# Expert stage of a fused block: unrolled tiles become a loop on every engine, and the slices of w1 come by DMA

**Trace summary.** The page is one execution under the profiler, slowest core; times in us unless marked ns, Lnnn a source line. Parts: engine busy times, 40 slices in busy tenths (PEclk is TensorE's granted clock), DMA queues, the critical chain, the costliest instruction groups (busy, mean ns, idle before and its releaser), DMA issues. The chain is left out here.

```text
span 1707.6 us, 30017 instructions
## 1 busy us (share of the span) xinstructions
PE 1325.9 (78%) x8976; PEld 1163.6 (68%) x8976; DVE 1174.4 (69%) x4084; ACT 947.1 (55%) x2055; POOL 864.1 (51%) x872
## 2 busy tenths in 40 slices
PE   2289899899998989989897329999999999622332
PEld 2278777777777877778776229999899999622222
DVE  7458888888888888888877426666666666445554
ACT  0266676766666667676664047677677677311111
POOL 2223666666666566666665525666666666600000
PEclk7599999999999999999997559999999999855555
DMA  9517222222222222222211454554454554289997
GB/s 351 203 44 159 75 94 74 93 90 76 94 78 88 88 79 93 67 97 93 76 66 67 123 131 144 170 171 158 165 169 159 170 167 161 107 321 329 328 323 273
DMA packets 117820, 248.10 MB, mean 145 GB/s; under 512 B 40480, under 2 KB 54048, under 8 KB 113440
## 3 DMA queue, kind: packets, MB, share of 16 engines
q1 hardware_dynamic: 82848, 157.82, 30.3%
q0 software_dynamic: 26112, 71.60, 11.2%
q10 hardware_dynamic: 8704, 16.78, 2.5%
HBM read 132.57 MB, written 113.57 MB: 144 GB/s over the span
## 5 line engine op out<-in xcount | busy, mean ns | idle before, releaser
L1433 POOL DMA_INDIRECT answers<-yy,dest_i x288 | 300.8, 1044 | 182.3 <-DVE yy L1574 84.9
L1270 POOL DMA_INDIRECT sent<-tn,slot_s x256 | 257.9, 1008 | 126.6 <-issue 66.8
L1655 PE MATMUL m_bank<-ident,tot 128*128 128x128 f32 x256 | 63.0, 428 | 159.6 <-DVE tot L1640 159.6
L1523 ACT ACTIVATE hid<-m_bank,b1s 128x512 f32<-128x512 f32 x144 | 99.0, 687 | 135.6 <-issue 82.9
L1655 PEld LDWEIGHTS m_bank<-ident,tot 128*128 128x128 f32 x256 | 50.2, 224 | 172.1 <-DVE tot L1640 172.1
L1482 PE MATMUL s_bank<-w2h,hh 128*128 x576 | 166.0, 288 | 0.7 <-DVE yy L1574 0.7
L1482 PE MATMUL s_bank<-w2h,hl 128*128 x576 | 160.1, 278 | 0.0
L1482 PE MATMUL s_bank<-w2l,hh 128*128 x576 | 160.0, 278 | 0.0
L866 ACT ACTIVATE ex<-sm,shift 128x264 f32<-128x264 f32 x128 | 65.7, 513 | 155.4 <-DVE shift L1028 155.4
L667 PE MATMUL m_bank<-wvo,band 128*128 128x258 f32 x960 | 132.8, 292 | 19.8 <-POOL band L1306 19.8
L1669 ACT ACTIVATE fin<-m_bank 128x512 f32<-128x512 f32 x64 | 38.2, 597 | 189.9 <-PE m_bank L1655 189.9
(11 more groups left out here) (221 smaller groups left out, 3880.1 us busy)
## 6 DMA issues: line engine op xcount, KB each, us to landing
xin<-sent SPq DMA_DIRECT2D x72, 516.0 KB, 3.7
got<-answers SPq DMA_DIRECT2D x32, 1024.0 KB, 7.3
xs<-in_x SPq DMA_DIRECT2D x32, 512.0 KB, 8.7
raw<-in_x SPq DMA_DIRECT2D x32, 512.0 KB
residual<-rsum SPq DMA_DIRECT2D x32, 512.0 KB, 3.0
res<-residual SPq DMA_DIRECT2D x32, 512.0 KB, 8.9
out_x<-fin ACTq DMA_DIRECT2D x32, 512.0 KB, 7.4
sent<-w_s SPq DMA_DIRECT2D x16, 512.0 KB, 8.2
```

The source lines that it names most:

```text
L1270: eng.indirect_dma_start(sent, bass.IndirectOffsetOnAxis(slot_s[:, par, j, k:k + 1], 0), tn[:, par, k, :], None).then_inc(scattered[par], 16)
L1433: eng.indirect_dma_start(answers, bass.IndirectOffsetOnAxis(dest_i[:, par, k:k + 1], 0), yy[:, par, k, :], None).then_inc(rows_out[par], 16)
L1523: eng.activation(hid[:, f, :], h_bank[f][:, :], ACT.Gelu, bias=b1s[:, par, f:f + 1])\
L1655: last = eng.transpose(m_bank[c][:, k * P:(k + 1) * P], tot[:, par, k, c * P:(c + 1) * P], ident[:, :])
```

**Old kernel.**

- median of 3 runs: 1708.26 us
- profiled execution: 1709.51 us, span 1707.6 us, mean clock 0.889
- TensorE busy: 1325.9 us (78%)
- VectorE busy: 1174.4 us (69%)
- ScalarE busy: 947.1 us (55%)
- GpSimd busy: 864.1 us (51%)
- share of DMA in 1050 to 1350 us: 0.51

**Task.**

```python
x = x + conv_attn(_gn(x), ...)                 # 3x3 neighbourhood attention, 4 x 256 x 64 x 64
t = _to_tokens(x)                              # 16384 tokens of 256
t = t + windowed_gated_sum(_ln_t(t), ...)      # window of 64 tokens
# the part that the change touches:
u = _ln_t(t)
probs = softmax(u @ router_w.T); rw, re = top_k(probs, 2); rw = rw / rw.sum(-1)
out = u
for e in range(8):
    h = gelu(u @ w1[e] + b1[e], approximate=False)
    y = h @ w2[e] + b2[e]
    out = out + combine[:, e:e+1] * y
t = t + out
```

**Modification.** The tiles of `tiles_loop` (used by the second and the third stage) run in a hardware loop of two tiles an iteration; the first six and the last four offsets stay unrolled. For the 72 tiles of the second stage the loop makes 33 iterations, for the 32 blocks of the third 13. Within the loop, block numbers and the values that waits compare with are computed in registers. The three ScalarE copies per tile are gone: two DMAs on SyncE's queue, 256 KB each, bring the slices of `w1h` and `w1l` from SBUF to SBUF, and the gelu reads its bias from `b1_all` through a register.

```diff
-        w_ready = sig("w_ready", "Xw")
+        w_slice = [sem(f"w_slice{i}") for i in range(2)]
...
         def tiles_loop(eng, n, body):
-            for off in range(-2, n + 2):
+            for off in range(-2, 4):
+                body(Iteration(None, off, n))
+            with eng.Fori(2, n // 2 - 1) as half:
+                for off in range(2):
+                    body(Iteration(half, off, n))
+            for off in range(n - 2, n + 2):
                 body(Iteration(None, off, n))
...
+                    if it.runs("X"):
+                        par = it.parity("X")
+                        e = entry(eng, expert_i, it.block("X"), E - 1)
+                        hid_ready[0].wait(eng, it.before(), "Hg0")
+                        h_full[1].wait(eng, it.before(), "Hf1")
+                        for slices, whole in ((w1hs, w1h), (w1ls, w1l)):
+                            eng.dma_start(slices[:, par, :, :].rearrange(flat).bitcast(f32),
+                                          whole[:, bass.ds(e, 1), :, :].rearrange("p e a b -> p (e a b)").bitcast(f32))\
+                               .then_inc(w_slice[par], 16)
...
                     if f == 0:
-                        w_ready.wait(eng, it.before(), "Xw")
+                        eng.wait_ge(w_slice[par], it.pair("H") * 32 + 32)
...
                 def body(it):
-                    if it.runs("X"):
-
-                        par = it.parity("X")
-                        e = entry(eng, expert_i, it.block("X"), E - 1)
-                        hid_ready[1].wait(eng, it.before(), "Hg1")
-                        eng.activation(w1hs[:, par, :, :].rearrange(flat),
-                                       w1h[:, bass.ds(e, 1), :, :].rearrange("p e a b -> p (e a b)"), ACT.Copy)
-                        eng.activation(w1ls[:, par, :, :].rearrange(flat),
-                                       w1l[:, bass.ds(e, 1), :, :].rearrange("p e a b -> p (e a b)"), ACT.Copy)
-                        eng.activation(b1s[:, par, :], b1_all[:, bass.ds(e, 1), :].rearrange("p e a -> p (e a)"),
-                                       ACT.Copy).then_inc(w_ready.sem, 1)
                     if it.runs("H"):
-                        par = it.parity("H")
-                        w_ready.wait(eng, it.before(), "Xw")
+                        e = entry(eng, expert_i, it.block("H"), E - 1)
                         for f in range(CC):
                             h_full[f].wait(eng, it, f"Hf{f}")
                             hl_ready[f].wait(eng, it.before(), f"Hl{f}")
-                            eng.activation(hid[:, f, :], h_bank[f][:, :], ACT.Gelu, bias=b1s[:, par, f:f + 1])\
+                            eng.activation(hid[:, f, :], h_bank[f][:, :], ACT.Gelu, bias=b1_all[:, bass.ds(e, 1), f])\
                                .then_inc(hid_ready[f].sem, 1)
```

More of the change, by code:

```diff
@@ L1338, in hybrid @@
         w1ls = eb("w1ls", [P, 2, CC, C], f32r)
-        b1s = eb("b1s", [P, 2, CC])
         split = sem("split")
```

**Effect.** Change in run time: +0.53%.

The changed kernel took 1717.58 us (median of 9 runs, 1713.5 to 1722.02) against 1708.74 us before (10 runs, 1703.43 to 1711.46): ratio 1.0053, 95% interval [1.0038, 1.0068]. It is slower, by half a per cent, and the interval is clear of 1; 1775 us had been forecast.

The account below looks back on a forecast made before the run. The prediction took TensorE to set the pace in the expert stage. It summed 1708 us, 46 us for the loop's back edges and 21 us for the slice DMAs to 1775 us, range 1711 to 1850.

Parts of the forecast that it names:

- 46 us for the loop: Expert stage, TensorE: 33 back edges, each bounded by 0 to 3.6 us for a code fetch, taken as 1.4 us.
- 21 us for the DMA of the slices: Expert stage: added slice DMAs make answers land later, costing TensorE 0.3 us a tile over 70 tiles.
- TensorE sets the pace, so ScalarE's copies are worth nothing: Expert stage: TensorE is busy 149.38 of 150 us, so removing ScalarE's copies alone gives nothing.
- the slack: Expert stage: 1.0 us between xl's end and TensorE's next product; answers landing over 1 us later cost TensorE the rest.

**Why the forecast had the direction right and the size wrong.**

The forecast was 1775 us, as 1708 plus 46 us for the loop plus 21 us for the DMA of the slices. Measured: 1717.58 against 1708.74 us, within the stated range of 1711 to 1850 and near its lower end. The direction came out right by the smaller of the two terms alone; the larger one measured nothing.

**The main cause of the half per cent** is the traffic of the slices. It delays the scattered answers; VectorE waits for those before it computes xl, and TensorE, which sets the pace, waits for xl. From 1050 to 1450 us (total us, times, longest), before and after:

```profile
DVE dest_i L1548 <- DMA answers<-yy,dest_i: 85.5, 63, 3.1
...
DVE dest_i L1549 <- DMA answers<-yy,dest_i: 140.1, 61, 3.0
```

In the expert stage that costs 5.9 us (first to last tile start 457.6 before, 463.5 after; 466.0 in a second profile of the same stage, taken with the third stage unrolled). With xl computed ahead of that wait and all else as changed, the stage took 458.4 us and the kernel 1.0025 [1.0005, 1.0045] of the time before instead of 1.0053 [1.0038, 1.0068]. With the loop alone and no slice DMA the stage took 458.4 us and the kernel 1.0006 [0.9994, 1.0018]. What is left of the 8.8 us, about 1 to 4 us, lies outside the tiles' steady pace. One piece of it can be seen: the first tile waits for its slices. Its xl lay ready for 0.94 us before TensorE began, against 0.15 us in the kernel before, and for 0.83 to 1.85 us in the five other kernels with slice DMAs. The rest stays open.

**TensorE sets the pace, so ScalarE's copies are worth nothing: consistent.** ScalarE's busy time in 150 us fell from 106 to 78 us and no tile got faster. No run removes the copies without adding the DMAs.

**46 us for 33 back edges: this step failed.** The forecast put 1.4 us on each, out of a bound of 0 to 3.6 us and without a row for it, and took TensorE to have no idle time that could hide a stall. With the loop alone 64 tiles of the stage took 410.0 us, before 410.6 us. There was no stall to hide. The code of the loop stays on chip: in the changed kernel TensorE's 33 branches lie between 1055 and 1472 us, and no packet of its fetch queue began between 1042 and 1477 us. In 1050 to 1450 us alone the unrolled kernel before moved 24:

```profile
q8 instruction: 24, 0.39, 0.4%
```

The branch takes 0.21 us on TensorE's sequencer and leaves no gap in the pace of the tiles; the matmuls already queued are the likely cover. The Trainium skill, "Runtime: NRT & Kernel Launch", section "Instruction fetch mechanics", says that a taken branch stalls if its target lies outside the window of fetched pages; the looped stage, with no fetch, never met that case. It also gives 16 KB as the unit of a fetch, and the trace agrees for TensorE (24 packets, 0.39 MB); the packets of the other code queue are of 8 KB (23 packets, 0.19 MB).

**21 us for the slices: right mechanism, size too large.** The forecast put 0.3 us on each of 70 tiles; measured are 6 to 8 us in all, about 0.1 us a tile. Two errors were in it. First the slack. The forecast counted 1.0 us, from the end of xl to TensorE's next use. But xl was itself waiting 1.10 us for xh, and that stands in the very row of xl that was quoted; in that tile the answers could land about 2.1 us later before TensorE paid anything. The answers did come later: VectorE was let go 2.9 us after the last send instead of 1.5 us (medians). In the median tile its wait ended 4.3 us after TensorE's start of a tile instead of 2.6 us, but xl ended only 0.6 us later (6.08 instead of 5.45 us), and the time from there to TensorE's next tile shrank from 0.90 to 0.35 us. The half of the tiles with under 0.35 us left carry about two thirds of TensorE's loss. The DMA share rose by 0.19, too, and not by 0.3. Second, the two parts were added as if independent. They are not: with the slices alone, all tiles unrolled, the stage took 482.5 us, 25 more than before; with the loop it is 6. That 25 lies near the 21 forecast is luck, since most of it comes with code fetches that the forecast did not have in this term.

**The loop gives back 14 to 19 us of what the slices cost.** By the times of the whole kernel (1.0138 of before with the slices alone, 1.0053 with slices and loop) it is about 14 us, by the stage in the two profiles 19 us. Unrolled code streams in over the same DMA engines. At a DMA share of 0.51 this hardly shows (one tile of 64 took over 6.8 us); with the slices, at 0.68, 19 of 64 tiles are late. Unrolling only TensorE's tiles in the changed kernel brought 23 code packets of 16 KB back into 400 us and raised the stage from 463.5 to 476.1 us and the kernel from 1.0053 to 1.0098 of the time before. How a packet that takes 0.9 to 1.5 us delays answers by more than that is not shown; the packets' order on each DMA engine was not resolved. The Trainium skill, "DMA: Bandwidth & Descriptors", section "Queues, rings and completion order", says that an engine alternates between its queues a packet at a time. That fits answers standing behind a code packet, and no run here tests it.

**What to carry to other kernels.**

Follow slack through every wait of the chain: the row that ends last may itself have waited for something else, and that wait is slack as well. When transfers are added next to a long unrolled stage, count the instruction fetches among them; here a loop cost nothing in the stage, and without it the added DMA traffic cost two and a half times as much (23 us against 9 us for the whole kernel). A wait that only protects a buffer (here VectorE's wait for the answers) belongs behind the work that the pacing engine needs next; moving it there brought the stage back from 463.5 to 458.4 us, against 457.6 us before.

**What the runs showed of the hardware that was not expected.**

A loop over two tiles on TensorE ran 33 times without a fetch of its code and without a measurable gap: 6.407 us a tile against 6.416 us unrolled. TensorE's compare-and-branch takes 0.21 us (median), those of the other engines 0.045 to 0.056 us. Beside the slice DMAs, at a DMA share of 0.68, unrolled code whose fetches took 0.5% of the DMA engines' time went with 14 to 19 us more than the loop.
